# Fp32 transposes, half-batch maxima and weight magnitudes in PSUM, in a fused cross-attention and block-quantized FFN kernel

### Which function is being tuned?

```python
def _quantize_mx(x, ebits, mfrac, emax_elem, max_norm):   # blocks of 32
    sexp = floor(log2(max|block|)) - emax_elem
    return _quantize_elem(xb / 2**sexp, ebits, mfrac, max_norm) * 2**sexp
_q_act = lambda x: _quantize_mx(x, 2, 3.0, 2.0, 7.5)
_q_w   = lambda w: _quantize_mx(w, 2, 1.0, 2.0, 6.0)
def reference(x, ctx_512, w_gate, w_up, w_down):
    # 32 query heads and 8 key/value heads of 16; keys = values = ctx
    x = x + attention(layernorm(x), ctx_512, ctx_512)     # softmax(q k / 4) v
    y = layernorm(x)
    inter = silu(_q_act(y) @ _q_w(w_gate).T) * (_q_act(y) @ _q_w(w_up).T)
    return x + _q_act(inter) @ _q_w(w_down).T
```

### Which lines change?

The two layer normalisations move from VectorE to ScalarE (scale and bias, the bias made on GpSimd). q and k are transposed as fp32, once, and split into three bf16 terms after the transpose: ScalarE makes the first and second term, VectorE the residue out of PSUM, GpSimd the third. The values are loaded by DMA straight from the input. Row maxima go through their split, transpose and DRAM trip per half batch, and the lags shrink. The weight magnitudes are copied into PSUM by a product with the identity, into the bank that was the fourth score bank and the FFN's transpose bank, and the two rounding passes read them there. Weight chunks are loaded from ScalarE's queue. The memsets of `kT` and `va` leave VectorE. The power-of-two scales are used without a multiplication by 16. The fourth pair of score products moves ahead of the down product.

```diff
-LAG_STATS = -14
-LAG_LN = -13
-LAG_SPLIT = -12
-LAG_QT = -11
-LAG_STORE = -8
+LAG_STATS = -8
+LAG_LN = LAG_STATS + 1
+LAG_QT = LAG_STATS + 1
+LAG_SPLIT = LAG_STATS + 3
+LAG_STORE = LAG_STATS + 4
...
-LAG_NEG = 8
-LAG_M = 9
-LAG_EXP = 10
+HALF = KV // 2
+LAG_NEG = HALF
+LAG_M = HALF + 1
+LAG_EXP = HALF + 3
...
-DELAYS = (5, 3)
+DELAYS = (0,)
...
-        down_ps = ps("down_ps", [P, E])
+        both = ps("down_fbank", [P, 2 * E])
+        down_ps, fbank, wmag_ps = both[:, 0:E], both[:, E:2 * E], both[:, :]
...
-            banks = scores_ps + [down_ps] if s < LAG_FFN else scores_ps
+            banks = scores_ps + [down_ps] if W_STEPS[-1] + 3 <= s < LAG_DOWN else scores_ps
...
+                for c in range(NC):
+                    sp.dma_start(va[:, b % 4, c, :, 0:D],
+                                 ctx[b, c * P:c * P + P, :].rearrange("p (h d) -> p h d", d=D)).then_inc(va_set, 16)
...
+                b = early(s, LAG_SPLIT)
+                if b is not None:
+                    pool.wait_ge(q_two, b + 1)
+                    gp.tensor_tensor(qTs[:, 2], qres[:, :, :], qTs[:, 1], ALU.subtract).then_inc(q_three, 1)
...
+                    sc.activation(qTs[:, 0, first:first + n, :].rearrange("p c s -> p (c s)"), abank[:, 0:n * S],
+                                  ACT.Copy).then_inc(q_one, 1)
...
+                    if n + 2 < NCHUNK:
+                        sc.dma_start(wnat[n % 2].rearrange("p (r h) -> p r h", r=2), chunk_source(n + 2)).then_inc(w_loaded[n % 2], 16)
                     sc.activation(wmag[n % 2], wy[n % 2], ACT.Abs, scale=STEP).then_inc(w_mag, 1)
...
+                    sc.activation(y, xr[:, t // NC, t % NC], ACT.Identity, bias=mrstd2[:, :],
+                                  scale=rstd2[:, :]).then_inc(l2_done, 1)
...
-            ve.memset(va[:, :, :, :, :], 0.0).then_inc(va_zero, 1)
-            for i in range(3):
-                ve.memset(kT[i][KROWS:MROWS, :, :], 1.0).then_inc(k_ones, 1)
...
+                    ve.tensor_tensor(qres[:, first:first + n, :].rearrange("p c s -> p (c s)"), abank[:, 0:n * S],
+                                     qTs[:, 0, first:first + n, :].rearrange("p c s -> p (c s)"),
+                                     ALU.subtract).then_inc(abank_read, 1)
...
-                    ve.scalar_tensor_tensor(wsum, wmag[n % 2], FLOOR, wy[n % 2], ALU.max, ALU.add).then_inc(w_sum, 1)
+                    ve.scalar_tensor_tensor(wsum, wmag_ps, FLOOR, wy[n % 2], ALU.max, ALU.add).then_inc(w_sum, 1)
...
-                    ve.scalar_tensor_tensor(wq[n % 2], wmag[n % 2], FLOOR, wsum, ALU.max, ALU.subtract).then_inc(w_rounded, 1)
+                    ve.scalar_tensor_tensor(wq[n % 2], wmag_ps, FLOOR, wsum, ALU.max, ALU.subtract).then_inc(w_rounded, 1)
...
-                    ve.tensor_scalar(y, xt, meanvar2[:, 0:1], rstd2[:, :], ALU.subtract, ALU.mult).then_inc(l2_done, 1)
-                row_max(s, 3)
                 weights_add(s)
                 weights_round(s)
                 weights_clip(s)
+                row_max(s, 3)
...
-                        ve.tensor_scalar(qc[:, c, 0:E], xr[:, b, c], meanvar[:, c, 0:1], rstd[:, c:c + 1],
-                                         ALU.subtract, ALU.mult).then_inc(ln_done, 1)
...
-                    ve.tensor_tensor(qs[:, 2], qres[:, :, :], qs[:, 1], ALU.subtract).then_inc(q_three, 1)
...
+                    for j in range(n):
+                        for c in range(NC):
+                            last = te.transpose(abank[:, j * S + c * P:j * S + c * P + P],
+                                                qc[:, c, (first + j) * P:(first + j) * P + P], identf[:, :])
...
+                n = chunk(s, 1)
+                if n is not None:
+                    pe.wait_ge(w_mag, n + 1)
+                    if n >= 1:
+                        pe.wait_ge(w_rounded, n)
+                    for j in range(CH // 512):
+                        last = te.matmul(wmag_ps[:, j * 512:j * 512 + 512], ident[:, :], wmag[n % 2][:, j * 512:j * 512 + 512],
+                                         start=True, stop=True)
+                    last.then_inc(w_copied, 1)
```

More of the change, by code:

```diff
@@ L119, in build @@
         rstd2 = sb("rstd2", [P, 1], F32)
+        mrstd2 = sb("mrstd2", [P, 1], F32)
         ffn = sb("ffn", [P, 5120], F32)
         NBK = E // BLK
-        y_max, y_exp, y_scale, y_inv = (sb(n, [P, NBK], F32) for n in ("y_max", "y_exp", "y_scale", "y_inv"))
-        u_max, u_exp, u_scale, u_inv = (sb(n, [P, IB // BLK], F32) for n in ("u_max", "u_exp", "u_scale", "u_inv"))
+        y_max, y_inv = (sb(n, [P, NBK], F32) for n in ("y_max", "y_inv"))
+        u_max, u_inv = (sb(n, [P, IB // BLK], F32) for n in ("u_max", "u_inv"))
+        y_exp = [sb(f"y_exp{i}", [P, NBK], F32) for i in range(2)]
+        u_exp = [sb(f"u_exp{i}", [P, IB // BLK], F32) for i in range(2)]
         def part(first, words, dt):
@@ L127, in part @@
             return v if dt == F32 else v.bitcast(dt)
[L129 to L137, removed]
+        th = part(0, IB, F32)
+        upc = part(512, IB, F32)
+        gth = part(1024, IB, F32)
+        u = [part(1536 + IB * i, IB, F32) for i in range(2)]
+        u8, u8c = (part(2560 + 128 * i, 128, F8) for i in range(2))
+        uq = part(2816, 256, BF16)
+        uT = part(3072, 512, BF16).rearrange("p (t c i) -> p t c i", t=2, c=IB // P)
+        y = part(3584, E, F32)
+        y8, y8c = (part(4096 + 128 * i, 128, F8) for i in range(2))
+        yq = part(4352, 256, BF16)
+        hT = part(4608, 512, BF16).rearrange("p (t c i) -> p t c i", t=2, c=EC)
         CH = 1024
@@ L142, in build @@
         WB = CH // BLK
-        wy = [part(CH * i, CH, F32) for i in range(2)]
-        wsum = part(2 * CH, CH, F32)
-        wq = [part(3 * CH + CH // 2 * i, CH // 2, BF16) for i in range(2)]
+        wsum = part(0, CH, F32)
+        wq = [part(CH + CH // 2 * i, CH // 2, BF16) for i in range(2)]
+        wmag = [part(2 * CH + CH // 2 * i, CH // 2, BF16) for i in range(2)]
         late_x = xr[:, B - LATE:B].rearrange("p b c e -> p (b c e)")
         wnat = [late_x[:, CH * i:CH * i + CH] for i in range(2)]
-        wmag = [late_x[:, 2 * CH:2 * CH + CH // 2].bitcast(BF16), part(4 * CH, CH // 2, BF16)]
+        wy = [late_x[:, CH * i:CH * i + CH] for i in range(2, 4)]
         winv = [sb(f"winv{i}", [P, WB], F32) for i in range(2)]
@@ L194, in build @@
         q_one = sem("q_one")
[L195 removed]
+        ln_bias = sem("ln_bias")
+        l2_bias = sem("l2_bias")
         q_two = sem("q_two")
@@ L268, in batch, with halfbatch @@
             return k // KV if 0 <= k < STEPS and k % KV == 0 else None
+        def halfbatch(s, lag):
+            k = s - lag
+            return k // HALF if 0 <= k < STEPS and k % HALF == 0 else None
         def early(s, lag):
@@ L287, in extra_uses @@
         def extra_uses(s):
-            for part_ in range(3):
+            for part_ in (1, 2):
                 b = early(s, LAG_QT + part_)
                 if b is not None:
[L292 to L295, removed]
+                    return [("q", 3 * b + part_), None]
+            i, b = halfbatch(s, LAG_M), early(s, LAG_QT)
+            if i is not None or b is not None:
+                return [None if i is None else ("m", i), None if b is None else ("q", 3 * b)]
             for half in range(2):
@@ L381, in _ @@
                         sp.dma_start(qT[b % 2][rows, 16:32, :], qsrc[:, 16:32, :]).then_inc(qT_high, 16)
[L382 to L387, removed]
+                i = halfbatch(s, LAG_M)
+                if i is not None:
+                    b, half = i // 2, i % 2
+                    sp.wait_ge(abank_read, a_read["m", i])
+                    sp.dma_start(m_scratch[b, half].rearrange("t (h s) -> (t h) s", s=S), mT[:, :]).then_inc(m_stored, 16)
+                    sp.wait_ge(m_stored, 16 * (i + 1))
+                    sp.dma_start(qT[b % 2][KROWS:MROWS, HH * half:HH * half + HH, :].rearrange("t h s -> t (h s)"),
+                                 m_scratch[b, half]).then_inc(m_loaded, 16)
                 v = stage(s, LAG_DOWN + 1)
@@ L398, in _, with identities, value_ones @@
             gp.memset(neghalf[:, :], -0.5).then_inc(half_set, 1)
[L399 to L407, removed]
-            pool.wait_ge(half_set, 1)
+            pool.wait_ge(half_set, 1)
+            def identities():
+                gp.memset(ident[:, :], 0.0).then_inc(id_zero, 1)
+                gp.memset(identf[:, :], 0.0).then_inc(id_zero, 1)
+                pool.wait_ge(id_zero, 2)
+                for m, made in ((identf, idf_one), (ident, id_one)):
+                    gp.affine_select(out=m[:, :], in_=m[:, :], compare_op=ALU.not_equal, fill=1.0, base=0,
+                                     pattern=[[-1, P]], channel_multiplier=1).then_inc(made, 1)
+            def value_ones():
+                gp.memset(va[:, :, :, :, :], 0.0).then_inc(va_zero, 1)
+                pool.wait_ge(va_zero, 1)
+                gp.memset(va[:, :, :, :, D:D + 1], 1.0).then_inc(va_one, 1)
```

(97 more changed lines are left out.)

158 lines of the change are left out of this document (57 added, 101 removed).

### Where does the old version spend its time?

One profiled execution on the slowest core, in us unless ns is written; L12 is line 12 of the kernel. 1 busy time (PEld: TensorE's weight loads), 2 busy tenths in 40 slices (PEclk: granted clock), 3 DMA queues, 4 the chain that ended last, 5 costly groups with the idle time before them and its releaser, 6 DMA issues.

```text
span 702.5 us, 10808 instructions
## 1 busy us (share of the span) xinstructions
PE 480.7 (68%) x3456; PEld 243.2 (35%) x3456; DVE 603.9 (86%) x1100; ACT 378.8 (54%) x665; POOL 412.5 (59%) x378
## 2 busy tenths in 40 slices
PE   0221433433668678889889888989989979876674
PEld 0110322321234334444434444534444434432221
DVE  8999999997788567998999899898898887888885
ACT  1341622523456486577557667766666667743341
POOL 3666555673553135765876667576685775565553
PEclk9999999955568899999999999999999999999997
DMA  4126746864562644518607242740750000000000
GB/s 159 58 97 124 150 94 165 92 152 101 108 63 64 86 50 86 79 20 121 97 8 82 88 46 30 111 66 1 84 67 16 1 22 16 1 16 15 16 2 30
DMA packets 61672, 47.10 MB, mean 67 GB/s; under 512 B 3480, under 2 KB 52376, under 8 KB 61592
## 3 DMA queue, kind: packets, MB, share of 16 engines
q1 hardware_dynamic: 61616, 46.41, 38.0%
HBM read 33.95 MB, written 12.45 MB: 66 GB/s over the span
## 4 chain that ended last, share of the span: by engine, by line
DVE 34%; issue 21%; POOL 18%; PE 18%; DMA 5%; ACT 2%; SPq 2%; POOLq 0%; DVEq 0%; ACTq 0%
DVE nm L633 6%; DVE ffn L687 4%; PE abank L917 4%; POOL ffn L423 4%; POOL ffn L472 4%; DVE ffn L679 4%; DVE ffn L733 3%; PE scores L842 3%; DVE wmax L609 3%; PE down_ps L927 2%; PE scores L824 2%; POOL xr L496 2%; PE gate_ps L888 2%; DVE qs L796 2%; DMA xr<-in_L_ffn_w_down 1%
## 5 line engine op out<-in xcount | busy, mean ns | idle before, releaser
L512 ACT ACTIVATE pt<-scores 128x512 f32<-128x512 f32 x256 | 151.5, 600 | 67.9 <-PE scores L842 66.2
L633 DVE TENSOR_REDUCE nm<-scores 128x2 f32<-128x512 f32 x220 | 148.1, 681 | 40.2 <-PE scores L824 40.2
L423 POOL TENSOR_TENSOR ffn<-ffn,u_inv 128x512 fp8e4<-128x512 f32 x64 | 67.0, 1048 | 116.9 <-DVE u_inv L619 116.9
L842 PE MATMUL scores<-qT,kT 99*128 99x512 bf16 x256 | 103.7, 407 | 42.0 <-DVE nm L633 15.9
L824 PE MATMUL scores<-kT,qT 96*128 96x256 bf16 x440 | 92.8, 302 | 38.1 <-DVE nm L633 13.1
L472 POOL TENSOR_TENSOR ffn<-ffn 128x512 f32<-128x512 f32 x64 | 85.5, 1336 | 16.6 <-ACT ffn L549 13.3
L432 POOL TENSOR_TENSOR ffn<-ffn,wscale 128x1024 bf16<-128x1024 bf16 x24 | 51.3, 2136 | 56.6 <-DVE ffn L693 56.6
L927 PE MATMUL down_ps<-wT,ffn 128*128 128x512 bf16 x256 | 68.9, 393 | 15.4 <-ACT ffn L555 8.7
L917 PE MATMUL abank<-pt,va 128*32 128x256 f32 x1024 | 73.9, 409 | 1.4 <-DVE att L646 1.4
L888 PE MATMUL gate_ps<-wT,ffn 128*128 128x512 bf16 x256 | 67.3, 386 | 10.2 <-ACT ffn L599 6.0
L824 PEld LDWEIGHTS scores<-kT,qT 96*128 96x128 bf16 x440 | 42.4, 106 | 80.1 <-ACT pt L512 18.4
(11 more groups left out here) (86 smaller groups left out, 964.0 us busy)
## 6 DMA issues: line engine op xcount, KB each, us to landing
qT<-q_scratch SPq DMA_DIRECT2D x96, 128.0 KB, 5.7
q_scratch<-qTs SPq DMA_DIRECT2D x8, 960.0 KB, 5.9
xr<-in_x SPq DMA_DIRECT2D x8, 512.0 KB, 7.9
xr<-in_L_ffn_w_gate SPq DMA_DIRECT2D x8, 512.0 KB, 3.4
xr<-in_L_ffn_w_up SPq DMA_DIRECT2D x8, 512.0 KB, 4.0
xr<-in_L_ffn_w_down SPq DMA_DIRECT2D x8, 512.0 KB, 4.4
out<-xr SPq DMA_DIRECT2D x16, 256.0 KB, 3.4
kT<-q_scratch SPq DMA_DIRECT2D x48, 64.0 KB, 6.3
```

What stands on the lines that cost most here:

```text
L423: gp.tensor_tensor(blocks(u8), blocks(u[v % 2]), spread(u_inv[:, :]), ALU.mult, saturate=False).then_inc(u8_done, 1)
L512: sc.activation(pt[g % 2][:, tc, hp * 512:hp * 512 + 512], s_bank["exp", 4 * g + n][:, :], ACT.Exp, scale=float(D) ** -0.5).then_inc(exp_d ...
L633: ve.tensor_reduce(nm[:, b % 2, c, h:h + 2], scores, AX.X, ALU.max, negate=True).then_inc(max_done, 1)
L842: te.matmul(s_bank["exp", 4 * g + n][:, :], kT[b % 3][0:MROWS, kv, tc * P:tc * P + P], qT[b % 2][0:MROWS, h:h + 2, :].rearrange("p h s -> ...
```

### How long did it take before?

| | |
|---|---|
| median of 3 runs | 706.15 us (704.94 to 707.07) |
| profiled execution | 704.38 us, span 702.5 us |
| PE busy | 480.7 us, 68% |
| VectorE (DVE) busy | 603.9 us, 86% |
| ScalarE (ACT) busy | 378.8 us, 54% |
| GpSimd (POOL) busy | 412.5 us, 59% |

### What was expected?

It took VectorE and TensorE as both nearly full in full steps, neither around 200:250. Savings of 20 (steps), 12 (normalisations), 5 (memsets) and 10 us (rounding) sum to 47 us, giving 659 us, 8 times in 10 between 630 and 692.

### Faster or slower?

New time over old: 0.9471, so faster.

The changed kernel takes 668.6 us (median of 4 runs, 666.5 to 669.8) against 705.6 us before (median of 4): ratio 0.9471, interval 0.9445 to 0.9498, 37 us less. Two launches further down, 712.6 and 2449.3 us of the kernel with the first normalisation back on VectorE, fell into a slower state of the chip and are left out of its time. The changed kernel's profiled execution took 666.5 us with a span of 664.7 us. VectorE's busy time fell from 603.9 to 538.0 us; the others hardly changed.

A forecast was written before the change was run, and what follows sets the result against it.

The forecast's parts named there:

- four steps fewer: Filling and draining: the loop runs 95 steps instead of 99; four steps at 7.6 us are 30 us, 20 credited.
- both normalisations off VectorE: VectorE: 17.1 + 16.8 us of normalisation go to ScalarE; a third counted, 12 us, as TensorE is as full.
- rounding passes read magnitudes from PSUM: Weight steps: rounding pass and the addition before it fall from 1.87 us nearer 1.68; 24 steps at 0.4 us, 10 us.
- memsets of kT off the front of VectorE: Start of VectorE's queue: the kT memsets leave it, saving 5 us.
- Full steps gain from shorter VectorE work: Full steps: VectorE (44.93 of 50 us) and TensorE (44.68) are nearly full, so shorter VectorE work saves time there.
- The strongest way to the other side: Weight steps: one chain through the PSUM magnitudes costs 3 us in each of 24, 72 us, giving 731 us; slower 0.09.

### Why was the prediction right?

The forecast was 659 us, 630 to 692, faster; the kernel took 668.6 us against 705.6 us. The gain came out at 37 us where 47 us were forecast. The direction and most prices were right for the reasons given; that the sum came within 10 us is partly luck, as shown below.

**The main cause.** The first FFN product starts at 216.5 us instead of 262.0 us. Of these 45 us, the weight steps give 24 us and the filling behind them, four steps instead of eight, 22 us. Everything after that product takes 448.2 us instead of 440.5 us, although VectorE has less work in it: the store of the row maxima to DRAM, which come back from there as rows of q, is issued behind twelve loads of q and k in the same queue, and TensorE waits for that trip 22.0 us in five waits. With the trip issued ahead of these loads, and nothing else changed, the part after the first FFN product takes 418.5 us and the kernel 636.5 us.

Of the 24 us in the weight steps, 11 us go back when the rounding passes read the magnitudes from SBUF again (the last scaling of weights then ends at 209.5 us instead of 198.9 us), and 3 us when the fourth pair of score products goes back to its old place (202.3 us). The first normalisation, four batches of 2.6 us on VectorE in these steps before, fits the rest, but no trace shows its share.

**The terms of the sum.** Each was measured by undoing it on the changed kernel; a price is the time that undoing it cost.

| | forecast, us | measured, us |
|---|---|---|
| four steps fewer | 20 | 17 (FFN four steps later: 685.7 us) |
| both normalisations off VectorE | 12 | 6 (second put back: 674.5 us) and 9 (first put back: 0.0129 of 707 us) |
| rounding passes read magnitudes from PSUM | 10 | 12 (read from SBUF again: 680.7 us) |
| memsets of kT off the front of VectorE | 5 | 0 (put back: 666.3 us) |
| place of the fourth score pair | not priced | 16 (put back: 684.4 us) |
| trip of the maxima behind the loads | not seen | -32 (put ahead: 636.5 us) |

The rows add up to 28 us, not to 37 us: they act on each other (the second normalisation costs 6 us with the late trip and 11 us without it), and the fp32 transposes, the values' own loads and the half-batch maxima were not undone alone.

- "Full steps gain from shorter VectorE work": not in this kernel. A batch of eight full steps took 60.6 us before and 61.2 to 62.3 us after, because of the late trip. With the trip ahead of the loads it took 55.6 us, and 58.3 us with the second normalisation put back on VectorE as well; so the reason was sound, and the gain was hidden by a wait that the forecast had not looked for. It could have been seen in the lags and in SyncE's program, which puts the trip of one step behind the loads of the same step: the lags now bring both into the same step (5, 13, 21, ...), where before they were four steps apart.
- The rounding passes: the time is right, the reason only in part. The forecast took 0.4 us a step from the difference between 1.87 and 1.68 us, the means of two forms of the rounding pass, which it put down to where the operands lie in SBUF. In the trace of the kernel before, 17 of the 24 rounding passes took 1.22 to 1.23 us, and the other seven, 2.81 to 3.51 us, all ran beside GpSimd. The magnitudes in PSUM ended that: the passes took 1.22 us each, against means of 1.66 and 1.68 us with the same schedule and the magnitudes in SBUF. So the two passes shrank by 0.9 us a step, twice what the forecast had counted, and half of it came out as time. The Trainium skill, "SBUF — State Buffer", section "SBUF: two separate sides", says that a VectorE operation with two SBUF inputs and a GpSimd operation that reads SBUF exclude each other for a whole instruction; the trace agrees: with both inputs in SBUF a pass took 1.22 us alone and up to 3.51 us beside GpSimd, and with one input in PSUM it took 1.21 to 1.23 us either way.
- The memsets: the step that failed. The forecast let 5 us come back when they left the front of VectorE's queue. VectorE's first weight maximum did start 5.4 us earlier (4.2 us instead of 9.5 us), but the memsets went to ScalarE, where they take 5.5 us ahead of the second chunk's magnitudes, and VectorE stands 6.2 us behind them. With the memsets put back at the front of VectorE it was 2.5 us ahead at the fourth chunk, lost 2 us of that by the eighth in a wait for a load of weights, and the weight steps ended at 198.4 us, in the changed kernel at 198.9 us.
- The place of the fourth score pair was named in the change and given no price. Put back, it cost 16 us, as much as the two normalisations together; alone in the kernel before it gave 4 us (703.6 us). VectorE was fuller there, 44.9 of 50 us, which is the likely reason that the move was worth less.
- The strongest way to the other side, that Abs, identity product and rounding become one chain that costs 3 us in each of 24 weight steps: it did not happen. TensorE did wait 58 us in front of the product, but the kernel without the product was 12 us slower.

The four priced terms measured 44 us one by one, against 47 forecast. The two that had no price, 16 us and -32 us, point opposite ways, and the range had room for their difference: that part is luck.

### What carries over to other kernels?

When lags move, list for every issuing queue what each step puts into it, in order: a small transfer that an engine needs in the next step must not stand behind bulk loads that have three steps' time. Here one block moved within SyncE's program was worth 32 us, nearly as much as the whole change. Work taken off the busiest engine is saved only if the engine that gets it does not stand in the same chain: three memsets that went from VectorE to ScalarE gave nothing. A relief of the busiest engine shows its worth only once the next wait is gone, and the price of one part depends on the others: the same move of a score pair gave 4 us alone and 16 us with the rest.

### What was not expected of the hardware?

The granted TensorE clock differed widely between profiles of nearly the same work, and hardly any time hung on it. The windows of the changed kernel,

```profile
40.00:100.00 60.00, 30.25 (x143) 15.47 (x144) 54.67 (x89) 21.15 (x24) 36.67 (x27) 0.53 0.72 146
```

and of the kernel with the trip ahead of the loads:

```profile
40.00:100.00 60.00, 29.56 (x140) 15.37 (x140) 53.89 (x85) 20.81 (x24) 36.61 (x26) 0.92 0.71 141
```

In one the mean is close to the lower level (1.2 GHz), in the other mostly the upper one (2.4 GHz), with TensorE half busy in both and standing up to 3.5 us at a time before the identity product. The products themselves lasted nearly as long in both (one identity product of 512 columns 615 and 589 ns on average, 30.3 and 29.6 us for all of TensorE), and the first FFN product came at 216.5 and 214.8 us. VectorE was busy 54.7 and 53.9 of the 60 us. Why the clock differed is not shown.
